# Early-fusion block on one core: ranks a period later, down products between the scores, values in groups, two SiLUs by tanh

**Profiler page.** One profiled execution on the slowest core, in us unless ns is written; L12 is line 12 of the kernel. 1 busy time (PEld: TensorE's weight loads), 2 busy tenths in 40 slices (PEclk: granted clock), 3 DMA queues, 4 the chain that ended last, 5 costly groups with the idle time before them and its releaser, 6 DMA issues. The chain is left out here.

```text
span 2175.9 us, 46628 instructions
## 1 busy us (share of the span) xinstructions
PE 1963.3 (90%) x15392; PEld 1668.7 (77%) x15392; DVE 1302.6 (60%) x4387; ACT 1146.9 (53%) x2638; POOL 773.9 (36%) x702
## 2 busy tenths in 40 slices
PE   3899589999999999999999999994799999999997
PEld 3896357767776777777676777773799999999997
DVE  4231548787787878787787878763344444444442
ACT  3553446566566666566566666541445545445442
POOL 4100113443433334344433433442144444444444
PEclk9999659999999999999999999996899999999999
DMA  9851400100101000100101010112778778788784
GB/s 241 174 124 39 80 8 21 32 28 24 36 24 33 26 28 28 32 28 24 34 25 32 27 29 26 32 28 68 173 182 195 177 184 188 176 194 183 178 196 89
DMA packets 211699, 187.41 MB, mean 86 GB/s; under 512 B 52532, under 2 KB 192792, under 8 KB 211544
## 3 DMA queue, kind: packets, MB, share of 16 engines
q1 hardware_dynamic: 179480, 157.11, 27.1%
q0 software_dynamic: 32112, 29.23, 9.1%
HBM read 140.31 MB, written 48.09 MB: 87 GB/s over the span
## 5 line engine op out<-in xcount | busy, mean ns | idle before, releaser
L1583 POOL DMA_INDIRECT out<-task_out,task_ids x159 | 268.1, 1686 | 389.7 <-DVE task_out L1516 333.2
L1135 POOL DMA_INDIRECT dispatched<-rows,dest x192 | 242.4, 1263 | 259.7 <-DVE rows L848 202.9
L1625 PE MATMUL psum<-task_w,task_hidden 128*128 128x192 f32 x1908 | 318.9, 326 | 0.5 <-DVE task_out L1514 0.5
L1625 PEld LDWEIGHTS psum<-task_w,task_hidden 128*128 128x128 f32 x1908 | 308.9, 190 | 0.8 <-issue 0.8
L1294 PE MATMUL psum<-back_t,w 96*128 96x273 f32 x1024 | 249.5, 396 | 1.2 <-DVE expert_fill L842 0.8
L1294 PEld LDWEIGHTS psum<-back_t,w 96*128 96x128 f32 x1024 | 194.5, 191 | 50.8 <-issue 11.3
L1552 ACT ACTIVATE task_hidden<-psum,task_b 128x384 f32<-128x384 f32 x318 | 183.4, 580 | 78.3 <-PE psum L1614 76.5
L1542 ACT ACTIVATE task_w_hi<-task_w 128x768 fp32r<-128x768 f32 x106 | 83.8, 838 | 252.6 <-DMA task_b<-expert_b 252.6
L352 PE MATMUL psum<-w_class,pixels_t 128*128 128x192 f32 (+1 forms) x840 | 141.6, 335 | 9.8 <-DVE pixels_t L255 9.7
L1098 POOL TENSOR_TENSOR v_ext<-v,gate_tmp 91x576 f32<-91x576 f32 x32 | 37.3, 1166 | 311.9 <-DVE gate_tmp L712 311.9
L1514 DVE TENSOR_TENSOR task_out<-psum,task_b 128x192 f32<-128x192 f32 x159 | 56.8, 357 | 147.2 <-PE psum L1625 147.2
(11 more groups left out here) (213 smaller groups left out, 4607.5 us busy)
## 6 DMA issues: line engine op xcount, KB each, us to landing
task_w<-in_ffn_w SPq DMA_DIRECT2D x53, 576.0 KB, 4.2
task_w<-in_ffn_w SPq DMA_DIRECT2D x53, 384.0 KB, 4.4
task_w<-in_ffn_w SPq DMA_DIRECT2D x106, 192.0 KB, 4.5
pixels<-in_x SPq DMA_DIRECT2D x28, 672.0 KB, 12.1
task_rows<-dispatched SPq DMA_DIRECT2D x53, 288.0 KB, 3.3
h<-tokens SPq DMA_DIRECT2D x34, 204.8 KB
h_again<-tokens SPq DMA_DIRECT2D x34, 204.8 KB
out<-h SPq DMA_DIRECT2D x32, 204.8 KB
```

Of the source, the lines that this page charges most:

```text
L1135: PO.indirect_dma_start(out=mem.xs, out_offset=bass.IndirectOffsetOnAxis(ap=di[:, t.lane, q, j:j + 1], axis=0), in_=row[:, t.lane, j, q, : ...
L1583: nc.gpsimd.indirect_dma_start(out=out, out_offset=bass.IndirectOffsetOnAxis(ap=ids[:, u % 4, q:q + 1], axis=0), in_=ys[:, p, q, :], in_of ...
L1625: last = MM(DOWN[q % 2][:, 0:D], hid[:, p, m, q * 128:(q + 1) * 128], w2[:, p, m, :], start=(m == 0), stop=(m == NM - 1))
```

**Starting point.**

| what | value |
|---|---|
| median of 3 runs | 2171.7 us (2170.06 to 2174.45) |
| the profiled execution's own time | 2177.77 us |
| its span | 2175.9 us |
| TensorE (PE) busy | 1963.3 us, 90% |
| VectorE (DVE) busy | 1302.6 us, 60% |
| ScalarE (ACT) busy | 1146.9 us, 53% |
| GpSimd (POOL) busy | 773.9 us, 36% |

**Computes.**

```python
h = tok_ref(x, W, b)                    # shifted image patches -> 196 tokens of 192
h = concatenate([h, txt], axis=1)       # 32 sequences of 273 tokens
h = h + attn_ref(layernorm(h), ...)     # the stage that the diff touches
h = h + ffn_ref(layernorm(h), ...)      # top 2 of 8 experts, 192 -> 768 -> 192, GELU

def attn_ref(x, ...):
    latent = silu(rmsnorm(x, ln_w) @ w_comp)
    q, k, v = split(latent @ w_qkv, 3)          # 12 heads of 16
    q, k = rope(rmsnorm(q, qn_w)), rope(rmsnorm(k, kn_w))
    q_f, k_f = elu(q) + 1.0, elu(k) + 1.0
    params = (latent @ w_reso).reshape(Bx, Lx, H, 4)
    gate = clip(sigmoid(amp(params) * cos(phase(params)) * temperature) * 1.2 - 0.1, 0.05, 0.95)
    kv_states = cumsum(k_f v_f gate dt / df) * df
    z_states  = cumsum(k_f dt / df) * df
    out = rmsnorm(q_f @ kv_states / clip(q_f @ z_states, 1e-05), memn_w)
    x = x + out @ w_proj * silu(latent @ w_outgate)
    xn = rmsnorm(x, ffn_ln_w)
    return x + (silu(xn @ w1) * (xn @ w2)) @ w3     # hidden 512
```

**Modification.** The router's ranks and destinations of a sequence, with the scatter, move into a fifth stage (o), one period behind the tail; there is one more edge period. In TensorE's order the last chunk's down products stand between the first and second scores of the next period, the state products behind the second scores, and the values of the third chunk are issued in three groups with transpositions, ranks and logits between them. The norm statistics of a sequence are computed in its own period, and its x_ln one period later. In VectorE's order the gate's polynomial follows the features and hidden blocks. ScalarE squares all q and k chunks before it copies them. The third and fourth SiLU are computed as a tanh on ScalarE and two products on VectorE; a SiLU of one column ends each of ScalarE's periods.

```diff
-    FIRST, LOOPS = 3, (B - 4) // 2
+    FIRST, LOOPS = 4, (B - 5) // 2
@@ VectorE
+                def half_silu(self, m):
+                    self.wait(f_silu, m, 4)
+                    V.scalar_tensor_tensor(th[:, m, :], th[:, m, :], 1.0, bank[FB[m]][:, 0:L], ALU.add, ALU.mult).then_inc(f_half, 1)
+
+                def hidden_of_half(self, m):
+                    self.wait(f_half, m - 2, 2)
+                    V.scalar_tensor_tensor(hid[:, m, :], th[:, m, :], 0.5, bank[FB[m] + 1][:, 0:L], ALU.mult, ALU.mult).then_inc(f_d, 1)
...
+            def period_begin(f_, a_, b_, t_, o_):
+                if a:
+                    a.scores(0, 0, 2)
+                    gated = Front(a_, FRONT - 2)
+                    gated.gate()
+                    gated.end()
+                if t:
+                    Back(t_).residual()
+                if a:
+                    a.scores(1, 0, 2)
                 if t:
                     t.norm_in()
                 if a:
-                    a.scores(0)
-                    a.state()
-                    a.scores(1)
+                    a.state(0)
+                    a.state(1)
+                if f_:
+                    norm_in(f_)
                 if t:
                     t.norm_out()
                 if b:
                     b.project()
                 if a:
-                    a.scores(2)
+                    a.scores(2, 0, 2)
+                if o:
+                    o.places()
+                if t:
+                    t.logits_in()
+                if o:
+                    o.destinations()
                 if t:
                     t.top()
...
             def period_end(...):
-                if t:
-                    t.places()
-                    t.end()
                 if a:
                     a.sums(0, 2, 0)
                     a.sums(2, 1, 6).then_inc(att_done, 1)
                     a.end()
                 if f:
                     f.head_norm(b)
-                    f.gate_argument(b)
+                    f.features(0)
+                    if b:
+                        b.half_silu(2)
+                    f.features(1)
+                    if b:
+                        b.hidden_of_half(2)
                     f.features(2)
                     if b:
-                        b.hidden(3)
-                    f.gate()
-                    f.end()
+                        b.half_silu(3)
+                        b.hidden_of_half(3)
+                    f.gate_argument()
...
-                if after:
-                    norm_in(after)
-                if b:
-                    b.residual()
@@ ScalarE
                 def silu(self, m):
                     self.wait(f_mm, m, 4)
-                    A(th[:, m, :], bank[FB[m]][:, 0:L], ACT.Silu).then_inc(f_silu, 1)
+                    if m < 2:
+                        A(th[:, m, :], bank[FB[m]][:, 0:L], ACT.Silu).then_inc(f_silu, 1)
+                    else:
+                        A(th[:, m, :], bank[FB[m]][:, 0:L], ACT.Tanh, scale=0.5).then_inc(f_silu, 1)
...
                 if b:
-                    for m in range(3):
+                    for m in range(2):
                         b.silu(m)
                 if f:
-                    f.features(0, 1, 2)
-                    f.qk_t(0)
+                    f.features(0)
+                if b:
+                    b.silu(2)
+                if f:
+                    f.features(1, 2)
                 if b:
                     b.silu(3)
                 if f:
+                    f.qk_t(0, 1, 2)
                     f.gate()
-                    f.qk_t(1, 2)
+                    A(warm[:, :], c("tokno", CH)[:, 0:1], ACT.Silu)
@@ GpSimd
                 if b:
                     root(b.n, 0, att_ss, att_rs)
                 if t:
                     rank(t)
+                if f:
+                    if a:
+                        waiter(pool, a.n)(xln_done)
+                    norm(f.n)
+                if t:
                     numbers(t)
                 if b:
                     root(b.n, 1, x1_ss, x1_rs)
                     residual(b)
-                if t:
-                    scatter(t)
+                if o:
+                    scatter(o)
                 if f:
                     values(f.n)
-                if after:
-                    norm(after.n)
@@ TensorE
                 if a:
-                    a.state(0)
                     a.scores(0)
-                    a.state(1)
+                if t:
+                    Back(t_).down_last()
+                if a:
+                    a.scores(1)
                 if b:
                     if t:
                         t.wait(h2_done)
                     b.att_t()
                 if a:
-                    a.scores(1)
+                    a.state(0)
+                    a.state(1)
                 if b:
                     b.project()
                 if a:
                     a.values(0)
                     a.scores(2)
+                if a:
+                    a.values(1)
                 if t:
                     if b:
                         b.wait(pr_d)
                     t.flat_t()
                 if a:
-                    a.values(1)
+                    a.values(2, [0])
+                    a.sums_t(0)
+                if o:
+                    if t:
+                        t.wait(fl_a)
+                    o.ranks()
                 if t:
                     t.logits()
                 if a:
-                    a.values(2)
-                if b:
+                    a.values(2, [1])
+                if f:
                     if t:
                         t.wait(lg_read)
-                    b.norm2_t()
+                    if o:
+                        o.wait(rk_read)
+                    f.x_t()
                 if a:
-                    a.sums_t(0)
-                if f:
-                    if b:
-                        b.wait(x2_a)
-                    f.x_t()
-                if t:
-                    t.ranks()
-                if a:
+                    a.values(2, [2])
                     a.sums_t(1)
                 if f:
                     f.latent()
+                if b:
+                    b.norm2_t()
                 if a:
                     a.sums_t(2)
                 if f:
-                    if t:
-                        t.wait(rk_read)
-                    f.qk()
+                    f.qk(b)
...
                 if b:
                     b.down(3)
-                    b.down_last()
```

More of the change, by code:

```diff
@@ L372, in sequences @@
 def sequences(nc, mem, I, out):
-    FIRST, LOOPS = 3, (B - 4) // 2
-    assert B % 2 == 0 and B >= 6
+    FIRST, LOOPS = 4, (B - 5) // 2
+    assert B >= 7
     SCALE_MEAN = float(D) ** -0.5
@@ L491, in stages @@
                 seq = lambda d: Seq(i, m - d)
-                return seq(0), seq(1), seq(2), seq(3), seq(-1)
+                return seq(0), seq(1), seq(2), seq(3), seq(4)
             def at_edge(m):
                 given = lambda s, k: s if 0 <= m - k < B else None
-                return [given(s, k) for s, k in zip(stages(0, m), (0, 1, 2, 3, -1))]
+                return [given(s, k) for s, k in zip(stages(0, m), range(5))]
             for m in range(FIRST):
@@ L505, in periods @@
             end(*at_edge(FIRST + 2 * LOOPS))
-            for m in range(FIRST + 2 * LOOPS + 1, B + 3):
+            for m in range(FIRST + 2 * LOOPS + 1, B + 4):
                 begin(*at_edge(m))
@@ L526, in _, with period @@
             sp.dma_start(out[NTOK:NTOK + T, :].rearrange("(c p) d -> p c d", c=TC), pad_x[:, :, 0:D]).then_inc(st_pad, 16)
-            def period(f, a, b, t, after):
+            def period(f, a, b, t, o):
                 if b:
@@ L616, in _, with __init__ @@
             dve.sem_inc(tables, 1)
-            FRONT, ATT, TAIL = 26, 4, 11
+            FRONT, ATT, TAIL, PLACES = 26, 4, 6, 5
             class Front:
-                def __init__(self, f):
-                    self.n, self.lane, self.k, self.wait = f.n, f.lane, 0, waiter(dve, f.n)
+                def __init__(self, f, k=0):
+                    self.n, self.lane, self.k, self.wait = f.n, f.lane, k, waiter(dve, f.n)
                 def link(self, *instructions, meanwhile=lambda: None):
@@ L631, in link, with gate_argument @@
                     dve.wait_ge(front_step, self.n * FRONT + self.k)
-                def gate_argument(self, k):
+                def gate_argument(self):
                     self.wait(rest_a, NCH - 1, NCH)
-                    if k:
-                        k.hidden(2)
-                    features0 = lambda: self.features(0)
                     par = tg[:, :, 0:NPAR].rearrange("p c (h j) -> p c h j", j=4)
@@ L648, in gate_argument @@
                     self.link(cosine(5))
-                    self.link(cosine(4), meanwhile=lambda: self.features(1))
+                    self.link(cosine(4))
                     self.link(cosine(3))
@@ L657, in rotate @@
```

(108 more changed lines are left out.)

60 lines of the change are left out of this document (35 added, 25 removed).

**Effect.** The kernel now needs 2.3% less time.

The changed kernel takes 2124.6 us (median of 4 runs, 2121.4 to 2128.1) against 2173.1 us (4 runs) for the kernel before: ratio 0.977, 95% interval 0.976 to 0.979, or 48 us less. The profiled execution took 2124.89 us, its span is 2122.8 us.

The account below looks back on a forecast made before the run. The prediction took TensorE as busy over nine tenths of the stage, its own waits being what a new order can win. It summed 2171.7 - 63 + 25 + 3 to about 2136 us, range 2105 to 2172 us.

Parts of the forecast that it names:

- four waits of TensorE: TensorE's waits for features, transposed-row copy, ranks and hidden blocks: 2.0 us a period, nearly all to go, 63 us over 32 periods.
- the period of 37.2 us: Stage of the sequences: two successive TensorE waits, said to be for the third hidden block, put 37.2 us between them.
- the table load ahead of the fourth SiLU: ScalarE: with tanh, which ran under both tables, this load of 1.28 us moves behind the last copies.
- the term of +25 us: Third chunk's values begin about 0.8 us after TensorE could start them, by a count along VectorE: 25 us over the stage.
- 3 us for one more edge period: Stage of the sequences: one added edge period, nearly empty, was claimed to cost some 3 us.
- the full granted clock for the whole stage: Stage of the sequences: TensorE was taken as busy over nine tenths of every slice at the full granted clock.
- The other side: VectorE sets the period; new waits for masks, residual and v_ext of 2.6 us a period, about 2192 us; chance of slower 0.16.
- the gate's chain: VectorE: eleven small operations stand as one block ahead of the first scores, which wait for the same sequence's chain.

**Why the prediction came near, and which terms were wrong.**

The main cause of the 48 us, against 35 forecast: in the stage of the sequences TensorE no longer waits for VectorE and ScalarE between the features, the hidden blocks and the transpositions. A period fell from 37.2 to 34.4 us where VectorE's loop doesn't turn, and from 38.1 to 37.5 us where it does. With any one of four parts undone alone, nearly all of the gain or more is lost: with SiLU in place of tanh, the third one ahead of the exponentials again, the kernel took 2188.3 us, with the gate's operations between the features 2178.3 us, with the third chunk's values in one piece 2166.6 us, with the ranks in their own period 2165.5 us, against 2124.6 us for the change and 2173.1 us before. One tanh alone in the kernel before gave nothing (2172.6 us). The parts do not add up: undone one by one they cost 64, 54, 42 and 41 us. The reading that fits is that each of them removes one wait of a chain that runs through all engines. The other moves (state and last down products behind the scores, the statistics in their own period) were not undone alone.

- The prediction took four waits of TensorE (for the features, the copy of the transposed rows, the ranks and the hidden blocks), 2.0 us a period, and said that nearly all of it would go, 63 us. They went: their 26.6 us in 500 us have no counterpart after. Their price was too low. A period without a turn is 2.8 us shorter, although it holds a new wait of 0.5 us. A part of the difference is the weight loads that ran bare after each wait and now run under the product before: one stretch with waits of 1.2 us became 1.8 us shorter.
- It read the period of 37.2 us off the waits for a hidden block at 905.90 and 943.11. The period is right; the block is the fourth, not the third.
- It said that the table load ahead of the fourth SiLU would move out of the way, as tanh had run under both tables, the one of the exponentials and the one of SiLU. The trace shows it: no load between the exponentials and the tanh, and one of 1.28 us behind the copies. With SiLU back, both loads of the period stood in the chain and cost 2.0 us a period. The Trainium skill states that exp and tanh share a set (page "ScalarE: Activation LUTs", section "Table sets: the hidden batching unit"), and the trace agrees. The same page gives about 1283 ns for the load itself, as every load here shows, and adds a drain, 2.66 us in all (section "What ACT_TABLE_LOAD costs"); here the next activation starts within 0.02 us of the load's end (1012.80 + 1.28 to 1014.1, 1016.70 + 1.28 to 1018.00), and the measurement decides.
- **The failed step is the term of +25 us: a new wait of 0.8 us a period ahead of the third chunk's values.** That wait is 2.3 us in 500, or 0.17 us a period. The larger new wait stands elsewhere: 6.8 us in 500, 0.5 us in every period, ahead of the transposition of the attention rows, for the residual. The two are 0.7 us a period, so the size of the term came out near, by another path than the one that was counted. I had counted VectorE's operations one behind the other at their full length and put a wait at the end of the count.
- The prediction had no term for the turn of VectorE's loop. VectorE stands 2.8 to 3.2 us at each of 12 turns. Before, the turn fell ahead of the ranks' results, for which VectorE waited up to 1.9 us anyway, and a period with a turn was only 0.9 us longer. The change took that wait away and left the turn ahead of the attention sums, where TensorE waits for them: such a period is now 3 us longer. With the turn alone moved ahead of the ranks' results the kernel took 2089.0 us, all periods from the fourth on were about 34.6 us, and 36 us more were won.
- So the forecast came near by luck: what the new order wins was priced too low, and the turn at nothing. With the turn out of the way the kernel gains 84 us on the kernel before, some 12 of them what 13 turns cost there (0.9 us each), where 35 us were forecast.
- The Trainium skill says that a taken branch whose target lies outside the window of fetched instructions "forces a DMA fetch of the target page before execution can continue" (page "Runtime: NRT & Kernel Launch", section "Instruction fetch mechanics"). The trace agrees: in the changed kernel a packet of 8 KB of the instruction queue starts inside each of the 12 idle times at a turn, 0.9 to 1.2 us after VectorE fell idle. That the packet is VectorE's own is read from the times alone. From 1035.8 to 1038.4 us:

```profile
q14 instruction: 1, 0.01, 1.3%
```

- It gave 3 us for one more edge period. The edges cost 10 us. At the start the first norm statistics now stand behind the tables (5.3 us later, of which 1.3 us were lost before the stage). At the end the scatters of the last two sequences queue on GpSimd, and the experts start 4.6 us later.
- It took the full granted clock for the whole stage, where the sixth slice of the page before shows half. The second period fell from 44.8 to 36.3 us, as TensorE's clock stayed at half for less time in it. That is 8.5 us of the profiled difference which no order of work explains directly.
- The other side (VectorE becomes the loop that sets the period) came true in full for every second period only, and there by the turn. By the gate's chain it came true in small: the residual stands behind the gate on VectorE, and TensorE waits 0.5 us a period for it.

**What to carry to other kernels.**

When several engines pass one chain of waits round, price a change as a whole: a part alone may give nothing and still be needed. Look where each engine's loop branches back; here VectorE's turn cost some 3 us where TensorE waited behind it, and nothing ahead of a wait that was there anyway. When a change removes a wait, ask what was hiding under it.

**What the runs showed of the hardware.**

A loop's turn on VectorE costs nothing or 2.9 us, by its place alone: 2124.6 against 2089.0 us with the turn moved. In one turn of each its sequencer stands still for 2.8 us in either place; in a turn of the kernel before it was 4.0 us (657.23 to 661.22), and why it was longer there is open.

TensorE's granted clock can fall behind one wait of 2.4 us. Windows of the changed kernel (stretch, busy time of each engine, then PEclk), and TensorE's row in them:

```profile
890.00:894.00 4.00, 2.85 (x16) 1.49 (x15) 0.79 (x5) 3.25 (x9) 3.09 (x4) 1.00 0.24 71
894.00:898.00 4.00, 2.74 (x6) 1.27 (x7) 3.90 (x14) 1.80 (x8) 2.45 (x3) 0.82 0.20 58
898.00:902.00 4.00, 4.00 (x14) 2.89 (x14) 2.58 (x11) 1.04 (x4) 0.00 (x0) 0.75 0.01 3
902.00:906.00 4.00, 4.00 (x20) 3.38 (x19) 3.93 (x12) 2.88 (x6) 0.00 (x0) 1.00 0.00 0
...
895.26 3.38 PE L1248 MATMUL psum<-w_latent,latent 128*91 128x432 f32 x6 [2.41 <-DVE att L753]
```

0.82 and 0.75 are means over 4 us of the two levels, 2.4 and 1.2 GHz. The group takes 3.38 us instead of the 2.41 of the same group behind another turn, at 1040.42, where the wait was 2.15 us and the clock stayed at 1.00; and the period takes 36.0 us instead of 34.4. With the ranks in their own period the clock fell behind each of the 12 turns, after waits of 2.7 to 3.3 us, and the mean from 400 to 1300 us was 0.98. The length of the one wait doesn't decide it: in the changed kernel nothing fell behind 2.48 us (at 535.68), and with the gate's operations between the features the clock fell behind 2.14 us (at 999.47, where the group took 4.05 us). So a wait on TensorE can cost more than its length.

At the stage's start the low clock lasts longer. Windows of the kernel before:

```profile
290.00:300.00 10.00, 7.14 (x52) 5.90 (x53) 6.84 (x31) 5.08 (x14) 3.49 (x4) 0.50 0.01 2
300.00:310.00 10.00, 10.00 (x92) 8.39 (x95) 4.21 (x10) 2.33 (x5) 0.00 (x0) 0.50 0.00 0
310.00:326.00 16.00, 15.86 (x107) 10.62 (x103) 3.41 (x9) 7.99 (x21) 2.10 (x2) 0.54 0.09 28
```

And of the changed kernel:

```profile
296.00:306.00 10.00, 8.03 (x76) 6.93 (x77) 6.63 (x22) 6.08 (x16) 1.97 (x2) 0.50 0.01 2
306.00:322.00 16.00, 16.00 (x164) 12.79 (x163) 6.71 (x23) 7.42 (x22) 3.61 (x4) 0.78 0.10 28
```

TensorE had waited 7.9 us, up to 291.75 (before), and 7.1 us, up to 296.41 (after), and was busy nearly all the time from then on. Before, the clock came back at the end of the 36 us, in the changed kernel within the last 16 us. With the gate's operations between the features, and with the third chunk's values in one piece, the second period was as long as before the change (44.0 and 45.1 us). Why it stays low for so long while the engine is busy is open.
